# Layer 1's edge stage of a two-layer graph network: two chunks of edges per step instead of one

## The chip, the cores and the metric

The kernel runs on one core of a Trainium2 chip. The metric is the time of one execution on the device in microseconds (us). Below, TensorE, VectorE, ScalarE, GpSimd and SyncE are called by these names in prose; in the rows of the profile they are PE (with PEld for the loading of weights), DVE, ACT, POOL and SP.

## The reference

A graph of 625 nodes and 10,000 edges passes through two layers: graph attention (layer 0), then an equivariant message layer (layer 1). The change is in layer 1, and what it computes for the edges is, cut to its core (C = F = 128):

```
sj = xs[idx_j]                    # (edges, 128)      gathered scalars
vj = xv[idx_j]                    # (edges, 128, 3)   gathered vectors
Yv = Y1_SCALE * u                 # unit vector of the edge, 3 numbers
o0a, o0b = sj * Y0, einsum('efi,ei->ef', vj, Yv) / sqrt(3)
ova, ovb = sj[:, :, None] * Yv[:, None, :], vj * Y0
h = shifted_softplus(f_ij @ Wf1 + bf1)
W = (h @ Wf2 + bf2) * rcut_ij[:, None]
m_s = s2 * W[:, :2*F]             # s2 stacks o0a, o0b
m_v = v2 * W[:, 2*F:4*F, None]    # v2 stacks ova, ovb
agg = segment_sum([m_s, m_v], idx_i, num_segments=n)
```

Each edge so gives eight products of 128 columns: one from sj, three from sj times the unit vector, one from the dot product of vj and the unit vector, and three from vj. They are added up per destination node and then pass two small matrix products.

## The kernel before

**Stages.** Layer 0 and the filters W of layer 1 come first. The filters are stored in DRAM, scattered into slots sorted by destination tile (`slots_dram[1]`), and the gathered table `x_table` of the projected node features is written. Then comes the edge stage of layer 1, in two passes over CH = 84 chunks of 128 slots; the output projections end the kernel.

**First pass, one chunk c after the other.** SyncE loads slot c (518 columns: destination key, source index, unit vector, four filters) into one of WR = 32 buffers. GpSimd copies its key column into `keys` (L613) and gathers its 512 columns of node features into one of XR = 6 buffers `xg` (L616, an indirect DMA that may start once the buffer's last user has been read, semaphore `read_done`). VectorE then works, in this order: the products of sj with two filters (L1231, 256 columns, `t_done`), the second term of the dot product (L1234), the products of the chunk before with the vector filter for two vector components, kept for the second pass (`keep_vectors`, L1220, `read_done`), the third term (L1239), the one-hot matrix of the destinations (L1211, `oh3_done`), and the products of the dot product and the first vector component (L1243, `m_done`). ScalarE makes the first term of the dot product of chunk c+1 (`dot_first`, L799, `dot_a`) and then the three products with the unit vector of chunk c (L807, `tu_done`). TensorE adds the chunk into PSUM with the one-hot matrix as weights: 512 columns (L1551, after `tu_done` and `oh3_done`), then 256 columns (L1554, after `m_done`), which raises `agg1_mm`. A matmul of 32-bit data appears as two instructions in the trace.

**The rings.** The products lie in `M`, three chunks long (`c % 3`). A chunk's slot in `M` is taken by `dot_first(c)` on ScalarE and by L1231 on VectorE, and both wait for `agg1_mm` to reach c - 2, that is for TensorE to have finished chunk c - 3. The one-hots lie in `O`, four chunks long.

**Second pass.** VectorE makes the 84 one-hots again from `keys`, and TensorE multiplies them with the 256 kept columns (L1564). Kept vectors of chunks 0 to 51 have homes of their own, the others lie in their slot buffer.

**What sets the order.** Nothing is scheduled by a planner: each engine runs its instructions as the program lists them, and a waiting instruction holds all behind it on its engine.

## Time and profile before

| | us |
|---|---|
| time, median of 3 runs | 902.81 (901.81 to 903.49) |
| the profiled execution's own time | 906.6 |
| its span | 904.9 |
| TensorE busy | 702.9 (78%) |
| VectorE busy | 571.0 (63%) |
| GpSimd busy | 501.1 (55%) |
| ScalarE busy | 316.1 (35%) |

The span runs from the first to the last instruction of the profiled execution. The shares are means over stages with different limits. The granted clock of TensorE was 0.927 of full speed over the span; full speed is 2.4 GHz, and the lower level is half of it. The first pass of the edge stage lies between 684 and 836.5 us of the span, the second between 840 and 878 us.

### The profile page before, as it was taken

The numbers are of one execution on the slowest core, as the hardware profiler recorded it, in microseconds if no ns is written. First come the engines' busy times: TensorE is split into PE (matmuls) and PEld (weight loads), VectorE is DVE, ScalarE is ACT, GpSimd is POOL, SyncE is SP. The second block draws the span as 40 slices with busy tenths as digits, with TensorE's granted clock in tenths as the row PEclk, the third lists the DMA queues.
The fourth block names the chain that finished last, engine by engine and source line by source line (L and its number), as shares of the span: only waits on it lengthen the run. The fifth ranks groups of instructions, "written<-read, shape, count | busy, mean of one in ns | idle before, by whom it ended". The sixth has DMA issues, their size and how long they took to land.

```text
span 904.9 us, 10187 instructions
## 1 busy us (share of the span) xinstructions
PE 702.9 (78%) x2807; PEld 402.9 (45%) x2807; DVE 571.0 (63%) x1462; ACT 316.1 (35%) x706; POOL 501.1 (55%) x561
## 2 busy tenths in 40 slices
PE   0199885799988749999879998039946888888996
PEld 0166432455544425555447763014423333333785
DVE  7932635677664477898663233234417999999764
ACT  0124624577765640000232120000005676776012
POOL 5777776777775037777444445542417666675000
PEclk9999898799998969999989999559977999999999
DMA  8311984466679579866566777776489888743001
GB/s 271 75 5 41 330 231 120 94 170 163 157 201 338 151 218 355 255 187 182 165 190 159 200 214 194 192 193 170 109 275 378 292 290 299 242 142 100 1 1 58
DMA packets 101977, 167.59 MB, mean 185 GB/s; under 512 B 40700, under 2 KB 44614, under 8 KB 100672
## 3 DMA queue, kind: packets, MB, share of 16 engines
q1 hardware_dynamic: 60656, 96.17, 33.6%
q0 software_dynamic: 37616, 68.90, 28.6%
q10 hardware_dynamic: 3650, 1.87, 0.8%
q8 instruction: 25, 0.41, 0.2%
q14 instruction: 30, 0.25, 0.1%
HBM read 106.38 MB, written 60.31 MB: 184 GB/s over the span
## 4 chain that ended last, share of the span: by engine, by line
PE 29%; DVE 20%; DMA 20%; POOL 14%; issue 7%; SPq 5%; ACT 5%; ACTq 0%; DVEq 0%; POOLq 0%
POOL slots_dram L565 11%; PE PS L1463 8%; PE PS L1521 6%; DMA w_table<-WP 4%; DMA WP<-w_table 4%; PE PS L1564 4%; DMA slots_dram<-WP,pos 4%; PE PS L1316 3%; DVE ARENA L1243 3%; SPq L491 3%; DVE ARENA L1231 3%; DVE ARENA L1234 2%; DVE ARENA L1239 2%; POOL ARENA L616 2%; ACT WP L682 2%
## 5 line engine op out<-in xcount | busy, mean ns | idle before, releaser
L1551 PE MATMUL PS<-ARENA,O 128*128 128x512 f32 x168 | 94.4, 644 | 38.9 <-ACT ARENA L807 32.2
L565 POOL DMA_INDIRECT slots_dram<-BIG,pos x80 | 96.3, 1204 | 34.6 <-issue 28.2
L1316 PE MATMUL PS<-wf,WO 128*125 128x512 f32 x160 | 87.7, 656 | 15.5 <-ACT WP L682 14.1
L580 POOL DMA_INDIRECT logit<-s_table,gidx x88 | 84.0, 954 | 28.3 <-issue 26.5
L1463 PE MATMUL PS<-ARENA,O 128*128 128x512 f32 x176 | 97.1, 645 | 0.4 <-DVE ARENA L1131 0.4
L1068 DVE TENSOR_REDUCE MAXIMA<-PS 128x8 f32<-128x1024 f32 x44 | 53.9, 1224 | 50.0 <-PE PS L1396 47.5
L606 POOL DMA_INDIRECT slots_dram<-WP,pos x33 | 41.1, 1246 | 68.8 <-DVE WP L1120 53.0
L1521 PE MATMUL PS<-BIG,ARENA 128*128 128x512 f32 x160 | 72.0, 605 | 0.9 <-ACT ARENA L773 0.9
L682 ACT ACTIVATE WP<-PS,rcut 125x512 f32<-125x512 f32 x80 | 55.3, 691 | 48.2 <-PE PS L1316 27.3
L1499 PE MATMUL PS<-BIG 128*128 128x320 f32 x256 | 70.6, 439 | 1.6 <-ACT BIG L767 1.6
L616 POOL DMA_INDIRECT ARENA<-x_table,BIG x49 | 51.9, 1059 | 24.1 <-DVE BIG L1220 14.2
L601 POOL DMA_INDIRECT ARENA<-v_table,gidx x48 | 50.5, 1052 | 17.3 <-issue 10.1
L1499 PEld LDWEIGHTS PS<-BIG 128*128 128x128 f32 x256 | 49.4, 194 | 22.7 <-ACT BIG L767 2.0
L1120 DVE SCALAR_TENSOR_TENSOR WP<-brow,rcut,WP 125x512 f32<-125x512 f32 x33 | 24.2, 748 | 50.5 <-DMA WP<-w_table 50.4
L1551 PEld LDWEIGHTS PS<-ARENA,O 128*128 128x128 f32 x168 | 26.3, 191 | 66.5 <-issue 65.2
L1465 PEld LDWEIGHTS PS<-logit,O 128*128 128x128 f32 x176 | 34.0, 193 | 43.2 <-issue 43.2
L1554 PEld LDWEIGHTS PS<-ARENA,O 128*128 128x128 f32 x168 | 32.4, 193 | 41.3 <-issue 41.3
L606 POOL DMA_INDIRECT slots_dram<-MAXIMA,pos x23 | 28.7, 1248 | 39.4 <-DVE MAXIMA L1120 35.2
L1554 PE MATMUL PS<-ARENA,O 128*128 128x256 f32 x168 | 50.5, 382 | 0.0
L807 ACT ACTIVATE ARENA<-ARENA,BIG 128x128 f32<-128x128 f32 x147 | 47.9, 388 | 2.8 <-DVE ARENA L1231 2.6
L1521 PEld LDWEIGHTS PS<-BIG,ARENA 128*128 128x128 f32 x160 | 30.4, 195 | 36.5 <-issue 35.1
L1316 PEld LDWEIGHTS PS<-wf,WO 128*125 128x125 f32 x160 | 26.7, 197 | 36.2 <-ACT WP L682 19.0
(320 smaller groups left out, 1491.7 us busy)
## 6 DMA issues: line engine op xcount, KB each, us to landing
w_table<-WP SPq DMA_DIRECT2D x80, 224.0 KB
BIG<-slots_dram SPq DMA_DIRECT2D x49, 259.0 KB, 4.7
WP<-w_table SPq DMA_DIRECT2D x33, 226.6 KB
SLOTS<-w_table SPq DMA_DIRECT2D x24, 226.6 KB
MAXIMA<-w_table SPq DMA_DIRECT2D x23, 226.6 KB
BIG<-in_L_gnn_W_dram SPq DMA_DIRECT2D x16, 256.0 KB
s_table<-ARENA SPq DMA_DIRECT2D x3, 1280.0 KB, 9.4
s_table<-ARENA SPq DMA_DIRECT2D x3, 1220.0 KB, 9.6
```

The source lines that it names most:

```text
L565: pool.indirect_dma_start(out=slots_dram[0][:, :], out_offset=bass.IndirectOffsetOnAxis(ap=pos[:, 0, c:c + 1], axis=0), in_=pack[0][:, c, ...
L580: pool.indirect_dma_start(out=logit[:, c, :], out_offset=None, in_=s_table[:, :], in_offset=bass.IndirectOffsetOnAxis(ap=gidx[:, 2, c:c + ...
L606: pool.indirect_dma_start(out=slots_dram[1][:, :], out_offset=bass.IndirectOffsetOnAxis(ap=pos[:, 1, c:c + 1], axis=0), in_=stage[c % SR][ ...
L616: pool.indirect_dma_start(out=xg[:, c % XR, :, :].rearrange("p j f -> p (j f)"), out_offset=None, in_=x_table[:, :], in_offset=bass.Indire ...
L682: act.activation(w_st[c % WS][0:EP, :], bank[0:EP, :], ACT.Copy, scale=rcut[:, c:c + 1]).then_inc(S("job_sb"), 1)
L1068: dve.tensor_reduce(out=cmax[:, :, c], in_=pair(2 * (c % 2)).rearrange("p (h n) -> p h n", h=H), axis=X_AXIS, op=ALU.max).then_inc(S("max_ ...
L1316: ins = pe.matmul(bank[0:EP, :], hid[g % 2][:, j * EP:(j + 1) * EP], wf2[:, :], start=True, stop=True)
L1463: pe.matmul(PS[:, ds(tile, 1), :].rearrange("p a n -> p (a n)"), O[:, m, :], msgs[:, m, :], start=False, stop=False)
L1499: ins = pe.matmul(PS[:, 4 + 2 * (f % 2) + a, 0:NH], w1[:, k, f * P:(f + 1) * P], ht[:, k, a * NH:(a + 1) * NH], start=(k == 0), stop=(k == ...
L1521: ins = pe.matmul(PS[:, t, :], gelu_t[:, f, t * P:(t + 1) * P], w2[:, f, :], start=(f == 0), stop=(f == FT - 1))
L1551: pe.matmul(scatter_bank(tile), O[:, c % 4, :], M[:, c % 3, 0:4, :].rearrange("p m f -> p (m f)"), start=False, stop=False)
L1554: pe.matmul(scatter_half(tile), O[:, c % 4, :], M[:, c % 3, 4:6, :].rearrange("p m f -> p (m f)"), start=False, stop=False).then_inc(S("ag ...
```

## The change

The unit of the first pass is now a pair q of chunks (2q and 2q+1).

- `M` is four chunks long, used as two pairs (`m_pair(q)`, index q % 2). `xg` keeps its six buffers, used as three pairs. Slot buffers and the homes of the kept vectors lie in adjacent pairs, so that one access pattern covers two chunks.
- VectorE: one instruction for two chunks in the products of sj (now L1248, 512 columns), in the kept vectors (L1240, 512 columns), in the last products (L1263, 512 columns) and in the one-hots (L1232, 256 columns). The one-hot compares with a key from which the tile's offset has been subtracted, and this subtraction is now made by GpSimd (L630, two columns at once). The two terms of the dot product stay one instruction per chunk (L1252, L1258), since their scalar is per chunk.
- ScalarE: `dots_first(q)` makes the first terms of two chunks (L818), the unit-vector products are six per pair (L828); `tu_done` still rises per chunk.
- Semaphores: `read_done`, `keyed`, `t_done`, `m_done` and `oh3_done` rise once per pair. `agg1_mm` rises per chunk, and `dots_first(q)` and L1248 wait for it to reach 2(q - 1).
- TensorE: the same matmuls in the same order (now L1571, L1574, and in the second pass L1584). SyncE loads the same slots, waiting once per pair.

```diff
-        M = carve(3 * 7 * C).rearrange("p (w m f) -> p w m f", w=3, m=7)
+        M = carve(4 * 7 * C).rearrange("p (w m f) -> p w m f", w=4, m=7)
...
+        def m_pair(q):
+            return M[:, 2 * (q % 2):2 * (q % 2) + 2, :, :]
+        def x_pair(q):
+            return xg[:, 2 * q % XR:2 * q % XR + 2, :, :]
...
             for c in range(CH):
-                pool.wait_ge(*w_landed(c))
-                pool.tensor_copy(out=keys[:, c:c + 1], in_=w_buf(c)[:, 0:1]).then_inc(S("keyed"), 1)
-                if c >= XR:
-                    pool.wait_ge(S("read_done"), c - XR + 1)
+                if c % 2 == 0:
+                    pool.wait_ge(*w_landed(c + 1))
+                    pool.tensor_tensor(out=keys[:, c:c + 2], in0=w_pair(c // 2)[:, :, 0], in1=local[:, 1, c:c + 2],
+                                       op=ALU.subtract).then_inc(S("keyed"), 1)
+                    if c >= XR:
+                        pool.wait_ge(S("read_done"), (c - XR) // 2 + 1)
                 pool.indirect_dma_start(
...
-            def dot_first(c):
-
-                act.wait_ge(*x_landed(c))
-                if c >= 3:
-                    act.wait_ge(S("agg1_mm"), c - 2)
-                act.activation(M[:, c % 3, 4, :], xg[:, c % XR, 1, :], ACT.Copy, scale=unit(c, 0)).then_inc(S("dot_a"), 1)
-
-            dot_first(0)
-            for c in range(CH):
-                if c + 1 < CH:
-                    dot_first(c + 1)
-                act.wait_ge(S("t_done"), c + 1)
-                for i in range(3):
-                    ins = act.activation(M[:, c % 3, 1 + i, :], M[:, c % 3, 6, :], ACT.Copy, scale=unit(c, i))
-                ins.then_inc(S("tu_done"), 1)
+            def dots_first(q):
+
+                act.wait_ge(*x_landed(2 * q + 1))
+                if q >= 2:
+                    act.wait_ge(S("agg1_mm"), 2 * (q - 1))
+                for z in range(2):
+                    ins = act.activation(m_pair(q)[:, z, 4, :], x_pair(q)[:, z, 1, :], ACT.Copy, scale=unit(2 * q + z, 0))
+                ins.then_inc(S("dot_a"), 1)
+
+            dots_first(0)
+            for q in range(CH // 2):
+                if q + 1 < CH // 2:
+                    dots_first(q + 1)
+                act.wait_ge(S("t_done"), q + 1)
+                for z in range(2):
+                    for i in range(3):
+                        ins = act.activation(m_pair(q)[:, z, 1 + i, :], m_pair(q)[:, z, 6, :], ACT.Copy, scale=unit(2 * q + z, i))
+                    ins.then_inc(S("tu_done"), 1)
...
+            def pair_hots(q):
+
+                dve.tensor_tensor(out=O[:, 2 * (q % 2):2 * (q % 2) + 2, :],
+                                  in0=iota_n[:, :].unsqueeze(1).to_broadcast([P, 2, P]),
+                                  in1=keys[:, 2 * q:2 * q + 2].unsqueeze(2).to_broadcast([P, 2, P]),
+                                  op=ALU.is_equal).then_inc(S("oh3_done"), 1)
...
+            for q in range(CH // 2):
+                W, x, m = filters(q), x_pair(q), m_pair(q)
+                dve.wait_ge(*x_landed(2 * q + 1))
+                if q >= 2:
+                    dve.wait_ge(S("agg1_mm"), 2 * (q - 1))
+                dve.tensor_tensor(out=m[:, :, 0:7:6, :], in0=W[:, :, 0, :, :], in1=x[:, :, 0:1, :].to_broadcast([P, 2, 2, C]),
+                                  op=ALU.mult).then_inc(S("t_done"), 1)
...
-            for c in range(4, CH):
-                dve.wait_ge(S("agg2_mm"), c - 3)
-                one_hot(c, keys[:, c:c + 1])
+            for q in range(2, CH // 2):
+                dve.wait_ge(S("agg2_mm"), 2 * (q - 1))
+                pair_hots(q)
```

On ScalarE the edge stage reads, from its second chunk on, before (`ARENA` holds `M` and `xg`; `WO`, `HN` and `H` are homes of slot buffers; `agg1_mm` in brackets is the wait for TensorE):

```order
L799 ACTIVATE ARENA<-ARENA,WO 128x128 [waits x_in1]
L807 ACTIVATE ARENA<-ARENA,WO 128x128 [waits t_done]
L807 ACTIVATE ARENA<-ARENA,WO 128x128 x2
L799 ACTIVATE ARENA<-ARENA,HN 128x128 [waits agg1_mm,x_in1]
L807 ACTIVATE ARENA<-ARENA,WO 128x128 [waits t_done]
L807 ACTIVATE ARENA<-ARENA,WO 128x128 x2
L799 ACTIVATE ARENA<-ARENA,HN 128x128 [waits agg1_mm,x_in2]
```

and now, from its first pair on:

```order
L818 ACTIVATE ARENA<-ARENA,WO 128x128 [waits x_in0]
L818 ACTIVATE ARENA<-ARENA,WO 128x128
L818 ACTIVATE ARENA<-ARENA,HN 128x128 [waits x_in1]
L818 ACTIVATE ARENA<-ARENA,HN 128x128
L828 ACTIVATE ARENA<-ARENA,WO 128x128 [waits t_done]
L828 ACTIVATE ARENA<-ARENA,WO 128x128 x5
L818 ACTIVATE ARENA<-ARENA,HN 128x128 [waits agg1_mm,x_in2]
L818 ACTIVATE ARENA<-ARENA,HN 128x128
L828 ACTIVATE ARENA<-ARENA,HN 128x128 [waits t_done]
```

The wait for TensorE stood ahead of the one first product of chunk c+1, with the three unit-vector products of chunk c behind it. It now stands ahead of the two first products of pair q+1, with the six unit-vector products of pair q behind them.

On VectorE one chunk reads before (`O` are the one-hots, `BIG` here a home of kept vectors and slot buffers):

```order
L1231 TENSOR_TENSOR ARENA<-HN,ARENA 128x2x128 [waits agg1_mm,x_in1]
L1234 SCALAR_TENSOR_TENSOR ARENA<-ARENA,HN 128x128 [waits dot_a]
L1220 TENSOR_TENSOR BIG<-ARENA,WO 128x256 [waits m_done]
L1239 SCALAR_TENSOR_TENSOR ARENA<-ARENA,HN 128x128 [waits dot]
L1211 TENSOR_SCALAR O<-iota_n,local,HN 128x128
L1243 TENSOR_TENSOR ARENA<-HN,ARENA 128x256 [waits dot]
```

and a pair of chunks now:

```order
L1248 TENSOR_TENSOR ARENA<-HN,ARENA 128x2x2x128 [waits agg1_mm,x_in2]
L1252 SCALAR_TENSOR_TENSOR ARENA<-ARENA,HN 128x128 [waits dot_a]
L1252 SCALAR_TENSOR_TENSOR ARENA<-ARENA,HN 128x128
L1240 TENSOR_TENSOR BIG<-ARENA,HN 128x512 [waits m_done]
L1258 SCALAR_TENSOR_TENSOR ARENA<-ARENA,HN 128x128 [waits dot]
L1258 SCALAR_TENSOR_TENSOR ARENA<-ARENA,HN 128x128
L1232 TENSOR_TENSOR O<-iota_n,keys 128x256 [waits keyed]
L1263 TENSOR_TENSOR ARENA<-HN,ARENA 128x2x256 [waits dot]
```

Twelve instructions for two chunks have become eight; the order of the kinds of work is the same.

## Rows read from the trace of the kernel before

**Rows 1.** Windows: busy time and count by engine, TensorE's granted clock, DMA share, GB/s.

```profile
697.00:807.00 110.00, 92.32 (x250) 42.51 (x249) 110.00 (x368) 79.03 (x248) 75.05 (x124) 1.00 0.81 265
842.00:878.00 36.00, 35.52 (x164) 30.54 (x163) 27.50 (x81) 0.00 (x0) 0.00 (x0) 1.00 0.00 1
```

**Rows 2.** Timeline of VectorE, one chunk: start, duration, line, [idle before].

```profile
763.31 0.41 DVE L1231 TENSOR_TENSOR ARENA<-BIG,ARENA 128x256 f32<-128x256 f32 x1
...
763.65 0.34 DVE L1234 SCALAR_TENSOR_TENSOR ARENA<-ARENA,BIG 128x128 f32<-128x128 f32 x1
...
763.91 0.41 DVE L1220 TENSOR_TENSOR ARENA<-ARENA,BIG 128x256 f32<-128x256 f32 x1
764.25 0.34 DVE L1239 SCALAR_TENSOR_TENSOR ARENA<-ARENA,BIG 128x128 f32<-128x128 f32 x1
...
764.51 0.34 DVE L1211 TENSOR_SCALAR O<-iota_n,local,BIG 128x128 f32<-128x128 f32 x1
...
764.77 0.41 DVE L1243 TENSOR_TENSOR ARENA<-BIG,ARENA 128x256 f32<-128x256 f32 x1
765.11 0.41 DVE L1231 TENSOR_TENSOR ARENA<-BIG,ARENA 128x256 f32<-128x256 f32 x1
```

**Rows 3.** Timeline, TensorE's matmuls of one chunk after a wait and the next.

```profile
760.39 1.12 PE L1551 MATMUL PS<-ARENA,O 128*128 128x512 f32 x2 [0.92 <-ACT ARENA L807]
...
761.35 0.59 PE L1554 MATMUL PS<-ARENA,O 128*128 128x256 f32 x2
...
761.78 1.02 PE L1551 MATMUL PS<-ARENA,O 128*128 128x512 f32 x2
...
762.64 0.60 PE L1554 MATMUL PS<-ARENA,O 128*128 128x256 f32 x2
```

**Rows 4.** Timeline, ScalarE released by TensorE, both engines.

```profile
794.81 0.59 PE L1554 MATMUL PS<-ARENA,O 128*128 128x256 f32 x2
...
795.50 0.40 ACT L799 ACTIVATE ARENA<-ARENA,WP 128x128 f32<-128x128 f32 x1 [0.21 <-PE PS L1554]
```

**Rows 5.** Timeline, the first chunks: ScalarE's five products, then TensorE.

```profile
684.18 0.69 ACT L799 ACTIVATE ARENA<-ARENA,WO 128x128 f32<-128x128 f32 x2 [18.90 <-DMA ARENA<-x_table,WO]
...
684.78 0.97 ACT L807 ACTIVATE ARENA<-ARENA,WO 128x128 f32<-128x128 f32 x3
...
685.90 2.07 PE L1551 MATMUL PS<-ARENA,O 128*128 128x512 f32 x2 [15.49 <-ACT ARENA L807]
...
686.66 0.40 ACT L799 ACTIVATE ARENA<-ARENA,WO 128x128 f32<-128x128 f32 x1 [0.91 <-DMA ARENA<-x_table,HN]
...
688.61 1.88 PE L1551 MATMUL PS<-ARENA,O 128*128 128x512 f32 x2
```

**Rows 6.** Timeline, gathers on GpSimd, and ScalarE released by one.

```profile
680.27 0.97 POOL L616 DMA_INDIRECT ARENA<-x_table,HN  x1 [0.15 <-issue]
...
681.59 0.98 POOL L616 DMA_INDIRECT ARENA<-x_table,HN  x1 [0.15 <-issue]
...
753.82 0.97 POOL L616 DMA_INDIRECT ARENA<-x_table,BIG  x1 [0.57 <-DVE ARENA L1220]
...
758.97 0.40 ACT L799 ACTIVATE ARENA<-ARENA,H 128x128 f32<-128x128 f32 x1 [1.41 <-DMA ARENA<-x_table,BIG]
...
764.60 0.97 POOL L616 DMA_INDIRECT ARENA<-x_table,BIG  x1 [0.57 <-DVE ARENA L1220]
```

**Rows 7.** Windows of the same columns, for the granted clock.

```profile
680.00:690.00 10.00, 4.10 (x6) 2.18 (x7) 5.77 (x19) 3.93 (x13) 6.21 (x11) 0.50 1.04 390
690.00:700.00 10.00, 8.48 (x25) 4.10 (x24) 9.99 (x34) 7.20 (x24) 7.58 (x12) 0.98 1.01 371
110.00:120.00 10.00, 5.01 (x32) 2.75 (x32) 6.47 (x6) 6.49 (x6) 8.17 (x7) 1.00 1.00 314
160.00:170.00 10.00, 6.21 (x27) 3.42 (x28) 4.59 (x18) 3.29 (x9) 7.56 (x9) 0.60 0.15 26
```

**Rows 8.** Timeline, the end of the first pass and the start of the second.

```profile
836.67 1.89 PE L1433 MATMUL PS<-zero_w 128*128 128x512 bf16 x8
...
840.23 1.88 DVE L1253 COPY ARENA<-PS 128x512 f32<-128x512 f32 x3
842.03 3.30 DVE L1211 TENSOR_SCALAR O<-iota_n,local,keys 128x128 f32<-128x128 f32 x9
...
842.52 2.85 PE L1564 MATMUL PS<-BIG,O 128*128 128x256 f32 x12 [0.44 <-DVE O L1211]
```

**Rows 9.** The chain that ended last, the second pass.

```profile
842.52 34.80 PE PS L1564 x160
```

More of the change, by code:

```diff
@@ L231, in gnn_two_layer_kernel @@
         assert H * PAIRS <= SW
-        kept += [MAXIMA[:, n * 2 * C:(n + 1) * 2 * C] for n in range(2 * SW // (2 * C))]
+        KEPT = sb("KEPT", [P, 2 * 2 * C])
+        kept_pairs = [home[:, n * 4 * C:(n + 1) * 4 * C].rearrange("p (z i f) -> p z i f", z=2, i=2) for home in
+                      (PART2, ARENA[:, AGG_END:], MAXIMA[:, :], KEPT[:, :]) for n in range(home.shape[1] // (4 * C))]
         stage = [home[:, n * SW:(n + 1) * SW] for home, count in
@@ L355, in w_buf @@
         def w_buf(c):
-            return w_homes[c % WR]
+            return w_pairs[c % WR // 2][:, c % 2, :]
         def w_landed(c):
@@ L499, in _ @@
             for c in range(CH):
-                if c >= WR:
-                    sp.wait_ge(S("read_done"), c - WR + 1)
-                    sp.wait_ge(S("agg1_mm"), c - WR + 1)
-                    sp.wait_ge(S("keyed"), c - WR + 1)
+                if c >= WR and c % 2 == 0:
+                    sp.wait_ge(S("read_done"), (c - WR) // 2 + 1)
+                    sp.wait_ge(S("agg1_mm"), c - WR + 2)
+                    sp.wait_ge(S("keyed"), (c - WR) // 2 + 1)
                 sp.dma_start(w_buf(c), slots_dram[1][c * P:(c + 1) * P, :]).then_inc(S(f"w_in{c % WR // 8}"), 16)
@@ L1206, in _ @@
             tile_projected(NT - 1)
-            def one_hot(c, key):
-                dve.tensor_scalar(O[:, c % 4, :], iota_n[:, :], local[:, 1, c:c + 1], key, ALU.add, ALU.is_equal).then_inc(S("oh3_done"), 1)
-            def filters(c):
-                return w_part(c).rearrange("p (b f a) -> p a b f", b=2, a=2)
-            def keep_vectors(c):
-                dve.wait_ge(S("m_done"), c + 1)
-                dve.tensor_tensor(out=vector_kept(c), in0=xg[:, c % XR, 2:4, :],
-                                  in1=filters(c)[:, 1, 1:2, :].to_broadcast([P, 2, C]), op=ALU.mult).then_inc(S("read_done"), 1)
@@ L1245, in _, with keep_vectors @@
-            keep_vectors(CH - 1)
+            def pair_hots(q):
[3 more added lines that the diff above has]
+                                  op=ALU.is_equal).then_inc(S("oh3_done"), 1)
+            def keep_vectors(q):
+                dve.wait_ge(S("m_done"), q + 1)
+                dve.tensor_tensor(out=vectors_kept(q), in0=x_pair(q)[:, :, 2:4, :],
+                                  in1=filters(q)[:, :, 1, 1:2, :].to_broadcast([P, 2, 2, C]), op=ALU.mult).then_inc(S("read_done"), 1)
@@ new lines, in _ @@
+            for q in range(CH // 2):
[5 more added lines that the diff above has]
+                                  op=ALU.mult).then_inc(S("t_done"), 1)
+                dve.wait_ge(S("dot_a"), q + 1)
+                for z in range(2):
+                    dve.scalar_tensor_tensor(out=m[:, z, 4, :], in0=x[:, z, 2, :], scalar=unit(2 * q + z, 1), in1=m[:, z, 4, :],
+                                             op0=ALU.mult, op1=ALU.add).then_inc(S("dot"), 1)
+                if q:
+                    keep_vectors(q - 1)
+                dve.wait_ge(S("dot"), 4 * q + 2)
+                for z in range(2):
+                    dve.scalar_tensor_tensor(out=x[:, z, 0, :], in0=x[:, z, 3, :], scalar=unit(2 * q + z, 2), in1=m[:, z, 4, :],
+                                             op0=ALU.mult, op1=ALU.add).then_inc(S("dot"), 1)
+                dve.wait_ge(S("keyed"), q + 1)
+                pair_hots(q)
+                dve.wait_ge(S("dot"), 4 * q + 4)
+                dve.tensor_tensor(out=m[:, :, 4:6, :], in0=W[:, :, 1, :, :], in1=x[:, :, 0:2, :], op=ALU.mult
+                                  ).then_inc(S("m_done"), 1)
@@ L1246, in _ @@
+            keep_vectors(CH // 2 - 1)
             dve.wait_ge(S("agg1_closed"), 1)
@@ L1248, in _ @@
                             ).then_inc(S("agg1_half"), 1)
-            dve.wait_ge(S("keyed"), CH)
-            for c in range(4):
-                one_hot(c, keys[:, c:c + 1])
+            for q in range(2):
+                pair_hots(q)
             for t in range(0, NT, 2):
```

61 lines of the change are left out of this document (21 added, 40 removed).

## The prediction

> **What bounds the kernel now.** I read the windows of the two passes first, then the timeline of VectorE, TensorE, ScalarE and GpSimd over a few chunks, then the chain of waits. From 697 to 807 us VectorE is busy in all of 110 us, TensorE in 92, ScalarE in 79, GpSimd in 75 [rows 1]. One chunk on VectorE is six instructions without a gap: the 256-column ones hold it for 0.34 us from start to start, the 128-column ones for 0.26, so 3 x 0.34 + 3 x 0.26 = 1.80 us from one L1231 to the next [rows 2]. VectorE sets the pace of the first pass, 84 x 1.80 = 151 us. In the second pass it is TensorE: 160 matmuls in 34.80 us, 0.2175 each, 0.87 per pair of chunks [rows 9].
>
> The reader is to see one more thing, because it does not cost anything yet. ScalarE's first product for a chunk waits for TensorE: the matmuls end at 794.81 + 0.59 = 795.40, and L799 starts at 795.50, released by them [rows 4]. This is the ring of `M`: slots come free only when TensorE has read them. Behind that L799 stand, on ScalarE's own queue, the three products for which TensorE waits next.
>
> **The change on VectorE.** A pair is three 512-column instructions, four of 128 columns and one of 256. No row shows a 512-column product from SBUF. Its step lies between 0.34 (columns free) and 0.68 (nothing gained); the nearest row is three 512-column copies in 1.88 us, (1.88 - 0.07) / 3 = 0.60 each, where 0.07 is the tail by which an instruction's duration exceeds its step (0.41 to 0.34) [rows 2, 8]. I take 0.60, so 3 x 0.60 + 4 x 0.26 + 0.34 = 3.18 us per pair instead of 3.60. If VectorE still set the pace, that would be 42 x 0.42 = 17.6 us less.
>
> **The change in the ring of M.** Before, three slots of one chunk: ScalarE may take chunk c when TensorE has finished chunk c - 3. Now two slots of a pair: `dots_first(q+1)` may start when TensorE has finished pair q - 1. On ScalarE, in program order, comes `dots_first(q+1)`, and only then the six unit-vector products of pair q. And TensorE cannot begin pair q without the first three of these. So TensorE's work on pair q begins only after pair q - 1 is finished, two products for pair q + 1 are made and three for pair q: a closed loop with one pair in it, in which TensorE and ScalarE take turns. Before, the same loop had two chunks in flight and took at most (1.55 + 0.10 + 4 products of about 0.3 + 0.15) / 2 = 1.5 us per chunk, hidden under VectorE's 1.80. Its price now, for one pair:
>
> - TensorE: first chunk after a wait 761.35 - 760.39 = 0.96 us for the 512 columns, 0.43 for the 256; second chunk, flowing, 0.86, and the last two matmuls take 0.59 to their end. Sum 2.84 [rows 3]; 2.94 if the second chunk starts like the first.
> - TensorE's end to ScalarE's start: 0.10 [rows 4].
> - ScalarE: two first products and three unit-vector products. This very sequence stands once in the trace, from 684.18 to 684.78 + 0.97 = 685.75: 1.57 us [rows 5].
> - ScalarE's end to TensorE's start: 685.90 - 685.75 = 0.15 [rows 5].
>
> The sum is 4.66 us per pair (4.76 with the upper value) against 3.60 before. VectorE's 3.18 us lie beside it: L1248 of pair q may start at the end of pair q - 2, is held for the first products (dot_a) to about 0.85 us after that end, and L1263 of the pair ends near 3.6, while TensorE wants it at 4.66 + 1.82 = 6.5. VectorE will idle in every pair. GpSimd needs about 0.25 + 2 x 1.0 us per pair, also beside it; SyncE's loads are issued for a pair 16 pairs ahead and are not asked for. If only ScalarE's two extra products were off this loop it would still be 4.1.
>
> **The gathers** have six buffers as before, but are now released by pairs. `read_done` comes with L1240, in the iteration of the next pair: first products to 0.85, two times 0.26, then 0.68, so about 2.05 us after TensorE's end of a pair. GpSimd starts 0.27 later (764.60 against L1220's end at 764.32), the second gather about 1.0 after that. A gather took 758.97 - 753.82 = 5.15 us from its start to the release of ScalarE [rows 2, 6]. Sum 8.5 us, against two periods of 9.3: hidden by 0.8. In the opening, where the DMA share is 1.04, the second pair took 686.66 - 680.27 = 6.4 us [rows 5 to 7]; with that the sum is 9.75 and the period 4.9 instead of 4.66.
>
> **The sum for the first pass**, against the profiled execution. The first gathers land as before. The second pair of gathers follows with two key operations less before it (each 681.59 - 680.27 - 0.97 = 0.35), less some gap between gathers: about 0.5 earlier, 686.2 instead of 686.66. `dots_first(1)` now stands ahead of the first unit-vector products, so TensorE starts pair 0 at 686.2 + 1.57 + 0.15 = 687.9 instead of 685.90. The clock is at its lower level then (0.50 in 680 to 690) and a chunk takes 688.61 - 685.90 = 2.71; before, it reached the upper level four to five us after the first matmul (0.98 in 690 to 700) [rows 5, 7]. I take 5.1 us for pair 0: it ends at 693.0, pair 1 starts at 694.8, and after 39 periods pair 40 starts at 694.8 + 39 x 4.66 = 876.5. The last pair has no first products ahead of it and follows without a wait: 2.68 + 2.58 us for both, end at 881.8, where the closing matmuls begin. They began at 836.67 [rows 8]. The first pass grows by 45.1 us (by 49 with 4.76).
>
> **The second pass.** Two pairs of one-hots instead of four single ones stand ahead of the copies (0.68 for 1.04), the first pair after them is 0.07 longer: 0.3 us less. In the steady part VectorE may make pair q when TensorE has finished pair q - 2: 0.37 for the last matmul, 0.10, 0.41 for the instruction, 0.15 to TensorE are 1.03, while TensorE needs the result 0.22 + 0.87 = 1.09 after that matmul's start, or some 0.15 sooner where the weights are to be loaded ahead. So between 0 and 0.1 to 0.14 us per pair, 0 to 5 us over 40 pairs; I take 1, since by the matmul's own start it is covered. The pass changes by +0.7.
>
> Together 45.8 us: 906.6 becomes 952.4 for a profiled execution, and the median of 902.8 (3.8 below the profiled one) becomes 948.6, rounded to 949. Its own range is 943 to 958: period 4.6 to 4.8, second pass 0 to 5.
>
> **Rivals.**
>
> *VectorE stays the bound (faster).* The loop of TensorE and ScalarE would have to close in under 3.18 us; then 902.8 - 17.6 = 885. For it speaks that VectorE has no gap at all today [rows 1]. Against it: TensorE's 2.84 alone leaves 0.34 for five products that took 1.57. It decides only if ScalarE is not held by TensorE, and rows 4 show that it is. Chance 0.03; with a loop near 3.6 and thus no change 0.01. The Trainium skill, VectorE: DVE Perf Modes, section on the TRN2 errata, says that operations from SBUF pay a fixed latency each and advises tiles of at least 512 elements; the steps of 0.34 and 0.26 agree with it, and by that rule alone the change would give the 885.
>
> *The gathers close later than the loop.* Two gathers in a row instead of spaced, each slower: if they take 6.4 us all the time instead of 5.15, the period is 4.9 and the sum 39 x 0.24 = 9 us more, 958. For it: the bursts. Against it: the traffic per us falls by a fifth. Chance 0.10.
>
> *TensorE's clock falls.* TensorE will be busy in 2.84 of 4.66 us, 61%. The rows show 5.01 of 10 us busy at a clock of 1.00, and 6.21 of 10 at 0.60 [rows 7], so the trace shows both. At the lower level a pair takes 2 x 2.71 + 0.2 = 5.6 us and the period is 7.4; were it so for a quarter of the pairs, 10 x 2.8 = 28 us more, 977; for all, near 1060. The Trainium skill, TensorE: Matmul & The Clock Gate, section on the HAM clock gate, says that the array's clock is halved when the engine has been idle and so speaks against any change that makes TensorE wait; the 0.50 after its rest agrees. Chance 0.08.
>
> *The pairs do not do what they say*, because a broadcast over two dimensions makes the 512-column products no cheaper than two of 256. Then VectorE takes 3.6 us per pair and the loop hides it all the same: 949 again, so this is part of the forecast.
>
> **Numbers.** Forecast 0.78, gathers 0.10, clock 0.08, VectorE-bound 0.03, no change 0.01. The range runs from 938 (period 4.4) to 966, which takes in the gathers and leaves out the clock and the fast case. Faster by over 0.2% (about what a measurement of this kernel can tell) 0.03, within 0.2% 0.01, slower 0.96.
>
> **What would show it.** Right: starts of pairs on TensorE 4.6 to 4.8 us apart; L818 released by TensorE (L1574) nearly each time; TensorE's L1571 released by ScalarE's L828, with about 1.8 us idle per pair, some 75 us in all; VectorE idle over 50 us in the pass, and its 512-column instructions 0.68 long. Wrong: no idle time on VectorE, or L818 released by gathers throughout, or a granted clock well below 1.00 in the steady part.

## The result, and the profile after

The changed kernel takes 959.94 us (median of 4 runs, 954.37 to 966.38) against 903.15 before; the ratio is 1.0628, with a 95% interval of 1.0557 to 1.0698. The forecast was 949 us, the range 938 to 966. So it is slower, as forecast, and by 57 us where 46 were forecast. The profiled execution took 966.4 us, 59.8 more than that of before. It was the slowest of the four; the profiled execution of before (906.6) lay above its median too.

The page after, the span and the busy time of the engines:

```profile
span 964.6 us, 9821 instructions
PE 706.6 (73%) x2801; PEld 407.2 (42%) x2807; DVE 550.3 (57%) x1252; ACT 310.4 (32%) x706; POOL 524.8 (54%) x519
```

VectorE has 21 us less to do than before, as the change meant it to have, and the span is 60 us longer. Who waited for whom in the first pass (engine and line of the waiting instruction, its releaser, us in total, times, longest):

```profile
PE PS L1571 <- ACT ARENA L828: 94.6, 41, 18.0
ACT ARENA L818 <- PE PS L1574: 72.1, 28, 4.7
DVE ARENA L1248 <- PE PS L1574: 45.8, 28, 3.7
ACT ARENA L818 <- DMA ARENA<-x_table,BIG: 22.6, 9, 2.9
```

TensorE waits for ScalarE and ScalarE for TensorE: the first two rows are one loop. VectorE, which had no gap before [rows 1], waits for TensorE too. The fourth row is the part that the forecast had taken for hidden. One turn of the loop in the timeline of the kernel after:

```profile
775.70 1.12 PE L1571 MATMUL PS<-ARENA,O 128*128 128x512 f32 x2 [1.81 <-ACT ARENA L828]
...
777.95 0.59 PE L1574 MATMUL PS<-ARENA,O 128*128 128x256 f32 x2
...
778.64 0.69 ACT L818 ACTIVATE ARENA<-ARENA,HN 128x128 f32<-128x128 f32 x2 [2.21 <-PE PS L1574]
...
779.24 1.85 ACT L828 ACTIVATE ARENA<-ARENA,HN 128x128 f32<-128x128 f32 x6
...
780.36 1.12 PE L1571 MATMUL PS<-ARENA,O 128*128 128x512 f32 x2 [1.81 <-ACT ARENA L828]
```

From 775.70 to 780.36 are 4.66 us. TensorE ends at 777.95 + 0.59 = 778.54, ScalarE starts 0.10 later, TensorE starts again 1.72 us after that. These are the terms of the forecast's sum, which it had read from [rows 3 to 5].

**Where the 60 us are.** The first products of the pass start at 686.32 instead of 684.18 (+2.1, which lies ahead of the pass). The pass itself, from there up to the closing matmuls at 896.65, takes 210.3 us instead of 152.5 (+57.8; the forecast had +45.1). The second pass and what follows to 937.7 take 41.1 instead of 41.3 us. The rest is the same. The 2.1 us are small beside the spread of that start: in the traces of the other kernels below it lies anywhere between 672.5 and 682.4 us.

In the pass, pair 1 starts at 697.83 and pair 40 at 891.17 on TensorE: 193.3 us for 39 periods where 39 x 4.66 = 181.7 were forecast. By the starts of L818, 22 of the periods are 4.65 or 4.66 us, and the excess is in two kinds of pairs. In 12 periods L818 was released by a gather, 0.1 to 0.7 us late, 4.1 us in all. In 5 others, each directly behind such a period, TensorE ran partly at its lower clock; they took 5.9 to 6.4 us, 7.7 us more than five regular ones. One of each, gathers and issue first (GpSimd, VectorE, ScalarE):

```profile
776.21 2.03 POOL L634 DMA_INDIRECT ARENA<-x_table,H  x1 [2.59 <-DVE ARENA L1240]
...
776.71 0.68 DVE L1263 TENSOR_TENSOR ARENA<-HN,ARENA 128x512 f32<-128x512 f32 x1
...
778.54 0.94 POOL L634 DMA_INDIRECT ARENA<-x_table,H  x1 [0.30 <-issue]
...
783.74 0.69 ACT L818 ACTIVATE ARENA<-ARENA,H 128x128 f32<-128x128 f32 x2 [2.65 <-DMA ARENA<-x_table,H]
```

The first gather of a pair is issued in 2.03 us, not in the 0.97 of before [rows 6], and its issue ends at 778.24, 0.85 after the end of VectorE's L1263 (777.39). The second gather starts 0.30 us after that, 2.33 us after the first, and the pair has landed 5.2 us after the second's start. A pair at the lower clock, on TensorE and ScalarE, and the windows of this stretch and of the quiet last part of the pass (columns as in [rows 1]):

```profile
714.62 1.83 PE L1571 MATMUL PS<-ARENA,O 128*128 128x512 f32 x2
...
716.98 0.69 ACT L818 ACTIVATE ARENA<-ARENA,BIG 128x128 f32<-128x128 f32 x2 [3.90 <-PE PS L1574]
```

```profile
710.00:716.00 6.00, 4.07 (x8) 1.99 (x8) 3.38 (x8) 2.45 (x8) 4.08 (x5) 0.74 0.64 197
833.00:890.00 57.00, 34.61 (x99) 17.34 (x97) 40.95 (x97) 29.90 (x98) 36.75 (x35) 1.00 0.38 111
```

The two matmul instructions of 512 columns take 1.83 us there instead of 1.02, and ScalarE waits 3.90 us instead of 2.21. From 833 us on, where no slots are loaded any more, every pair takes 4.65 us at a clock of 1.00.

### The profile page after: what moved, and what is told of

Same layout as the page of the kernel before. It is cut to its first block, busy times and chain, and to the rows that moved or that the text cites. A ratio compares the mean times of both kernels' runs of the same rounds, so it can differ in the third digit from the quotient of the medians.

```text
span 964.6 us, 9821 instructions
## 1 busy us (share of the span) xinstructions
PE 706.6 (73%) x2801; PEld 407.2 (42%) x2807; DVE 550.3 (57%) x1252; ACT 310.4 (32%) x706; POOL 524.8 (54%) x519
## 4 chain that ended last, share of the span: by engine, by line
PE 42%; DMA 24%; DVE 11%; ACT 9%; SPq 5%; POOL 4%; issue 4%; ACTq 0%; DVEq 0%
PE PS L1483 7%; PE PS L1571 6%; PE PS L1541 5%; DMA w_table<-WP 4%; DMA ARENA<-x_table,BIG 4%; PE PS L1367 4%; DMA slots_dram<-WP,pos 4%; PE PS L1584 4%; PE PS L1336 4%; DMA WP<-w_table 3%; SPq L507 3%; PE PS L1574 3%; POOL ARENA L634 2%; ACT ARENA L828 2%; ACT ARENA L818 2%
## 5 line engine op out<-in xcount | busy, mean ns | idle before, releaser
L1571 PE MATMUL PS<-ARENA,O 128*128 128x512 f32 x168 | 97.0, 661 | 94.6 <-ACT ARENA L828 94.6
L634 POOL DMA_INDIRECT ARENA<-x_table,BIG x50 | 74.3, 1487 | 42.6 <-DVE BIG L1240 21.7
L1571 PEld LDWEIGHTS PS<-ARENA,O 128*128 128x128 f32 x168 | 30.2, 199 | 114.9 <-issue 112.2
L1574 PE MATMUL PS<-ARENA,O 128*128 128x256 f32 x168 | 53.6, 403 | 0.0
L1574 PEld LDWEIGHTS PS<-ARENA,O 128*128 128x128 f32 x168 | 34.3, 204 | 44.6 <-issue 44.6
L828 ACT ACTIVATE ARENA<-ARENA,BIG 128x128 f32<-128x128 f32 x150 | 46.1, 386 | 0.0
L1232 DVE TENSOR_TENSOR O<-iota_n,keys 128x256 f32<-128x256 f32 x84 | 35.2, 420 | 17.3 <-PE PS L1584 17.3
```

The costliest lines, as they stand in the source:

```text
L634: pool.indirect_dma_start(out=xg[:, c % XR, :, :].rearrange("p j f -> p (j f)"), out_offset=None, in_=x_table[:, :], in_offset=bass.Indire ...
L828: ins = act.activation(m_pair(q)[:, z, 1 + i, :], m_pair(q)[:, z, 6, :], ACT.Copy, scale=unit(2 * q + z, i))
L1571: pe.matmul(scatter_bank(tile), O[:, c % 4, :], M[:, c % 4, 0:4, :].rearrange("p m f -> p (m f)"), start=False, stop=False)
L1574: pe.matmul(scatter_half(tile), O[:, c % 4, :], M[:, c % 4, 4:6, :].rearrange("p m f -> p (m f)"), start=False, stop=False).then_inc(S("ag ...
```

## The experiments

Three things are to be told apart: the loop of TensorE and ScalarE through `M`, the loop of the gathers behind it, and the cost of the paired instructions themselves. Ratios are to the kernel before the change, run on the same chip, whose median lay between 898.6 and 901.3 us in these runs. The runs used several chips, so a difference between two of them is safer by the ratios than by the times. Periods are means over TensorE's pairs 1 to 40, unless a row or another engine is named.

### The loop alone, in the kernel before

```diff
-                if c >= 3:
-                    act.wait_ge(S("agg1_mm"), c - 2)
-                act.activation(M[:, c % 3, 4, :], xg[:, c % XR, 1, :], ACT.Copy, scale=unit(c, 0)).then_inc(S("dot_a"), 1)
+                if c >= 2:
+                    act.wait_ge(S("agg1_mm"), c - 1)
+                act.activation(M[:, c % 2, 4, :], xg[:, c % XR, 1, :], ACT.Copy, scale=unit(c, 0)).then_inc(S("dot_a"), 1)
```

VectorE's wait is changed in the same way, and every `c % 3` of `M` becomes `c % 2`.

> The kernel before the change with one edit: M holds two chunks instead of three, no pairs anywhere. Theory (a ring of two units, with ScalarE's first product of the next unit ahead of the unit-vector products of this one, lets TensorE and ScalarE only take turns): one turn is 1.55 us on TensorE, 0.10, 0.30 + 0.97 us on ScalarE, 0.15: 3.07 us per chunk instead of 1.80, 84 x 1.27 = 107 us more, about 1010 us, up to 1060 if TensorE's clock falls at 50% busy. Rival (the loss of the changed kernel has its cause in the paired instructions): no more than 20 us over 903.

Measured: 1009.43 us, ratio 1.1226 (1.1171 to 1.1282). One turn:

```profile
769.89 1.12 PE L1551 MATMUL PS<-ARENA,O 128*128 128x512 f32 x2 [1.52 <-ACT ARENA L807]
...
771.54 0.40 ACT L799 ACTIVATE ARENA<-ARENA,BIG 128x128 f32<-128x128 f32 x1 [1.79 <-PE PS L1554]
...
772.97 1.12 PE L1551 MATMUL PS<-ARENA,O 128*128 128x512 f32 x2 [1.52 <-ACT ARENA L807]
```

The period is 3.08 us where 3.07 were worked out. A ring of two units with ScalarE's order is enough to make this loop, without any pair. The feared fall of the clock did not come: this kernel's window from 697 to 830 us has TensorE busy in 67.44 of 133 us at 1.00.

### ScalarE's order in the changed kernel

```diff
             for q in range(CH // 2):
-                if q + 1 < CH // 2:
-                    dots_first(q + 1)
                 act.wait_ge(S("t_done"), q + 1)
                 for z in range(2):
                     for i in range(3):
                         ins = act.activation(m_pair(q)[:, z, 1 + i, :], m_pair(q)[:, z, 6, :], ACT.Copy, scale=unit(2 * q + z, i))
                     ins.then_inc(S("tu_done"), 1)
+                if q + 1 < CH // 2:
+                    dots_first(q + 1)
```

> From the changed kernel (960 us). ScalarE makes the six unit-vector products of pair q before the first products of pair q+1, so TensorE's pair q no longer waits behind a product that waits for TensorE's pair q-1. Theory 1 (the loop of TensorE and ScalarE sets 4.65 us per pair, and right behind it stands the loop of the gathers): the wait of TensorE for ScalarE shrinks, but then the gathers set the pace. From L1248 of a pair 1.8 us to the end of the kept vectors, the first gather then ends 0.85 us after VectorE falls idle (3.3 us), 0.3 more, 5.2 us for the second gather: 9.6 us for two periods, 4.8 us per pair against 4.96 on average now. Time about 950 to 955 us, ScalarE's L818 released by gathers nearly every time. Theory 2 (the loop of TensorE and ScalarE is the only thing that holds the pass): VectorE sets 3.2 us per pair, about 887 us.

Measured: 922.77 us, ratio 1.028 (1.0207 to 1.0354), 37 us less than the changed kernel (31 by the ratios), and inside neither theory's time. The waits of TensorE and of ScalarE now:

```profile
776.95 1.12 PE L1571 MATMUL PS<-ARENA,O 128*128 128x512 f32 x2 [1.06 <-DVE O L1232]
...
778.03 0.69 ACT L818 ACTIVATE ARENA<-ARENA,BIG 128x128 f32<-128x128 f32 x2 [1.58 <-DMA ARENA<-x_table,BIG]
```

TensorE no longer waits for ScalarE but for VectorE's one-hots (L1232). Gathers released VectorE in 33 of 40 pairs, as the first theory had it, but the pace is 4.19 us per pair and not 4.8: these gathers landed sooner, for example 3.5 us after the start of the second (774.54 to 778.03) instead of 5.2. The loop of the gathers is there; the length expected for it was too long by 0.6 us per pair.

### Three pairs in M

```diff
-        M = carve(4 * 7 * C).rearrange("p (w m f) -> p w m f", w=4, m=7)
+        M = carve(6 * 7 * C).rearrange("p (w m f) -> p w m f", w=6, m=7)
-                if q >= 2:
-                    act.wait_ge(S("agg1_mm"), 2 * (q - 1))
+                if q >= 3:
+                    act.wait_ge(S("agg1_mm"), 2 * (q - 2))
```

> From the changed kernel (960 us). M holds three pairs instead of two (four kept pairs move to tensors that are no longer in use), ScalarE's order stays; the waits for TensorE are for the pair three back, and the one-hots, whose ring stays at two pairs, wait for the pair two back. Theory 1 (two loops, gathers right behind): the loop of TensorE and ScalarE has two pairs in flight and could run at 2.3 us per pair, the gathers set about 4.8 us per pair, time 950 to 955 us. Theory 2 (only the ring of M): VectorE sets about 3.2 us per pair, about 887 us.

Measured: 940.78 us, ratio 1.0452 (1.0369 to 1.0535), below the 950 to 955 expected, a mean of 4.52 us per pair. ScalarE was released by gathers, no longer by TensorE. But ScalarE's order is still the old one, so a late gather of pair q + 1 holds back the unit-vector products of pair q, and TensorE with them: 4.52 instead of 4.19. The granted clock was 0.88 between 697 and 830 us, with TensorE busy in 94.49 of 133 us.

### One-hots one by one

```diff
-                dve.wait_ge(S("keyed"), q + 1)
-                pair_hots(q)
+                for z in range(2):
+                    ins = dve.tensor_scalar(O[:, 2 * (q % 2) + z, :], iota_n[:, :], local[:, 1, 2 * q + z:2 * q + z + 1],
+                                            w_buf(2 * q + z)[:, 0:1], ALU.add, ALU.is_equal)
+                ins.then_inc(S("oh3_done"), 1)
```

> From the changed kernel (960 us). In the first pass the one-hots are made as before by one instruction per chunk with a scalar key (one tensor input, 0.26 us each, 0.18 us more per pair on VectorE), all else in pairs. Theory (the first gather of each pair takes 2.03 us to issue instead of 0.97 because it waits while VectorE runs instructions with two tensor inputs, and the one-hot with one tensor input was the gap in which it could go on): the first gather takes 1.0 to 1.5 us, the about 13 pairs that waited for gathers (up to 0.7 us each) mostly no longer do, 3 to 6 us less, 954 to 957 us. Rival (the issue time has nothing to do with the one-hot's form): 2.03 us and 960 us as before.

Measured: 945.68 us, ratio 1.0499 (1.0429 to 1.0569). VectorE and GpSimd:

```profile
776.84 0.61 DVE L1258 SCALAR_TENSOR_TENSOR ARENA<-ARENA,H 128x128 f32<-128x128 f32 x2
...
777.19 1.10 POOL L634 DMA_INDIRECT ARENA<-x_table,BIG  x1 [2.08 <-DVE ARENA L1240]
777.36 0.60 DVE L1261 TENSOR_SCALAR O<-iota_n,local,H 128x128 f32<-128x128 f32 x2
...
777.88 0.68 DVE L1265 TENSOR_TENSOR ARENA<-H,ARENA 128x512 f32<-128x512 f32 x1
```

More work for VectorE, and a faster kernel. The issue takes 1.10 us instead of 2.03 and ends 0.84 after VectorE's L1258 (777.45), which stands ahead of the one-hots, instead of 0.85 after L1263. Every period from the second pair on is 4.65 or 4.66 us, none released by a gather, none at the lower clock. That is the forecast's period, in every pair. The gain is more than the 3 to 6 us that were expected, because the pairs at the lower clock went as well. The earlier issue is not all that changed for the gathers. While slots are loaded, the second gather also lands sooner after its start, in 3.95 us (median of pairs 4 to 25) where the changed kernel has 5.04. From L1248 to the landing it is 7.6 us instead of 9.6, and only 0.93 of these 2.0 us are the first gather's issue. Why the landing itself is quicker is not shown.

### A fourth pair of gather buffers in the changed kernel

```diff
-    XR = 6
+    XR = 8
```

Two kept pairs move to `brow`, which is no longer in use then.

> The changed kernel with one edit: four pairs of gather buffers instead of three (two kept pairs move to a tensor that is no longer in use). The first gather of a pair still takes 2.03 us to issue. Theory (the late issue costs time only through gathers that land after TensorE's end of a pair, and TensorE's lower clock only comes where a wait was made longer by that): every pair takes 4.65 us, no pair at the lower clock after the opening, 944 to 949 us as with single one-hots. Rival (the lower clock comes from the 60% busy TensorE itself): pairs of 5.9 to 6.4 us remain, 952 us or more.

Measured: 947.92 us, ratio 1.0491 (1.0435 to 1.0547). The issue of the first gather is as slow as in the changed kernel, on GpSimd:

```profile
773.33 2.03 POOL L638 DMA_INDIRECT ARENA<-x_table,BIG  x1 [1.09 <-DVE ARENA L1244]
775.66 0.94 POOL L638 DMA_INDIRECT ARENA<-x_table,BIG  x1 [0.30 <-issue]
```

and yet every period is 4.65 or 4.66. So two unlike edits, an earlier issue and a further buffer, give the same 1.049 to 1.050. What the changed kernel lost beyond the loop, 1.3 to 1.4% or some 12 us, was lost through gathers that landed late, the pairs at the lower clock behind them included. The rival of this run falls: between 697 and 830 us TensorE was busy in 80.90 us here and in 81.61 in the changed kernel, and the clock was 1.00 here and 0.94 there.

### TensorE kept busy

```diff
                           start=False, stop=False).then_inc(S("agg1_mm"), 1)
+                if c % 2:
+                    for n in range(6):
+                        pe.matmul(PS[:, 5 + n % 3, :], zeros_l, zeros_r, start=False, stop=False)
```

> From the changed kernel (960 us). Behind each pair TensorE runs six more matmuls of zeros (bf16, 512 columns, 0.21 us each, 1.3 us), added to banks whose sums they don't change, in the 1.8 us in which it waits for ScalarE. Theory (the difference between 4.65 and the mean of 4.96 us per pair comes from pairs that ran at TensorE's lower clock, 5.9 to 6.4 us long, and these come from the idle time): no more pair is over 5.5 us, granted clock 1.00 in the pass, 6 to 10 us less: 950 to 954 us. Rival (the lower clock does not follow from the idle time, or the fillers hold up the chain): no change, or longer by up to 1.3 us per pair (up to 1010 us).

Measured: 955.04 us, ratio 1.0611 (1.0544 to 1.0679). As a time this can't be told from the changed kernel, and it lies just above the 950 to 954 us expected. The windows of this kernel, and then of the changed one, can:

```profile
697.00:830.00 133.00, 113.70 (x387) 55.81 (x386) 91.77 (x219) 66.18 (x217) 89.34 (x83) 1.00 0.65 206
```

```profile
697.00:830.00 133.00, 81.61 (x208) 40.35 (x208) 87.74 (x210) 63.79 (x210) 84.43 (x78) 0.94 0.67 207
```

No period after the opening is over 5.4 us, and the clock is 1.00. The gathers are still late (the longest period is 5.32 us). So the pairs at the lower clock go when TensorE's idle time is filled; the gathers' lateness stays, and is its own.

### Two-input one-hots in the kernel before

```diff
-                dve.tensor_scalar(O[:, c % 4, :], iota_n[:, :], local[:, 1, c:c + 1], key, ALU.add, ALU.is_equal)
+                dve.tensor_tensor(out=O[:, c % 4, :], in0=iota_n[:, :], in1=keys[:, c:c + 1].to_broadcast([P, P]),
+                                  op=ALU.is_equal)
```

GpSimd subtracts the tile's offset from the key where it had copied it, and VectorE waits for `keyed` before each one-hot.

> The kernel before the change with one edit: the one-hots are made by an instruction with two tensor inputs (the iota and the key column, from which GpSimd has subtracted the tile's offset), chunk by chunk, so VectorE runs nothing but instructions with two tensor inputs in the first pass. Theory (a gather's issue waits while such instructions run): the issue no longer finds a gap as long as VectorE is busy, gathers go out late, VectorE comes to wait for them, L616 takes well over 1.0 us on average, and the pass gets longer by 15 to 60 us: 920 to 960 us. Rival: the issue is not touched, the one-hot is 0.06 us shorter, 898 to 903 us.

Measured: 904.63 us, ratio 1.0039 (0.9989 to 1.0089), far below the theory's 920 us. GpSimd does get in between the instructions of a VectorE that has no gap: from 721 to 732 us, for example, VectorE waits for nothing, and gathers are issued in 1.24 to 1.25 us, one in 1.70. Of the 84 issues, 41 take about 1.25 us, 8 take 1.70 and most others about 1.0, where 73 took about 1.0 and 11 took 1.44 before. GpSimd's own small subtraction takes 0.2 to 0.3 us in most chunks, and once far more, with a long wait of VectorE behind it:

```profile
795.44 3.79 POOL L613 TENSOR_TENSOR keys<-HN,local 128x1 f32<-128x1 f32 x1
...
804.76 0.42 DVE L1233 TENSOR_TENSOR ARENA<-HN,ARENA 128x256 f32<-128x256 f32 x1 [2.45 <-DMA ARENA<-x_table,HN]
```

The rival falls as well, though its time nearly fits. A chunk of VectorE takes 1.73 us instead of 1.80, but VectorE now waits for gathers nine times in the pass, 7.6 us in all, and four times for TensorE, 2.2 us, where it never waited before. From the first L1233 to the last are 156.6 us; for before these were 149.3. The times agree only because this profiled execution entered the pass 8.1 us earlier.

What stands is that VectorE's instructions delay GpSimd's, by an amount that depends on what runs at that moment, and that this makes gathers late. Which kinds hold it and which let it through is left open.

### Both edits, and an earlier release

First the edit of ScalarE's order and the one of the one-hots, both as shown above, together in the changed kernel:

> The changed kernel with both edits: ScalarE's unit-vector products of pair q ahead of the first products of pair q+1, and single one-hots with a scalar key in the first pass. Theory (with the loop of TensorE and ScalarE open, the gathers' loop sets the pace, and the late issue of the first gather is half a us of each period of it): 4.1 us per pair with the first edit alone become about 3.6 to 3.7, VectorE's own 3.36 is not reached; about 900 to 908 us against 901 to 903 before the change. Rival (the two edits remove everything that held the pass): 3.36 us per pair, about 892 us. Rival (the gathers themselves are slow, their issue does not matter): 4.1 us per pair, about 922 us.

Measured: 911.29 us, ratio 1.014 (1.0097 to 1.0183), 3.90 us per pair on average; 20 of 40 pairs were released by gathers, the others took 3.50 us. Better than each edit alone, but neither the theory's 3.6 to 3.7 us and 900 to 908 us nor VectorE's own 3.36. The next run changes the order on VectorE and what a gather waits for:

```diff
                                   op=ALU.mult).then_inc(S("t_done"), 1)
+                single_hot(q, 0)
                 dve.wait_ge(S("dot_a"), q + 1)
...
-                if q:
-                    keep_vectors(q - 1)
+                dve.wait_ge(S("t_done"), q + 1)
+                dve.tensor_tensor(out=vectors_kept(q), in0=x_pair(q)[:, :, 2:4, :],
+                                  in1=filters(q)[:, :, 1, 1:2, :].to_broadcast([P, 2, 2, C]), op=ALU.mult).then_inc(S("read_done"), 1)
+                single_hot(q, 1)
                 dve.wait_ge(S("dot"), 4 * q + 2)
...
                         pool.wait_ge(S("read_done"), (c - XR) // 2 + 1)
+                        pool.wait_ge(S("m_done"), (c - XR) // 2 + 1)
```

> As the run before it, and VectorE's order within a pair is new: products of sj, one-hot 1, second terms, kept vectors of this pair (not of the pair before), one-hot 2, third terms, last products; the gather buffers of a pair are released at the end of its own last products, 1.8 us earlier than in the middle of the next pair, and the one-hots lie where the two gathers are to be issued. Theory (gathers' loop): from the release 0.27 us, then the first gather goes on at one-hot 1, the second at one-hot 2, 2.0 us into the next pair, and lands 4 to 5 us later, 6.2 to 7 us into it where 6.7 are to be had: VectorE sets the pace with 3.36 to 3.5 us per pair, 42 x 0.1 to 0.24 = 4 to 10 us less than the kernel before the change: 892 to 899 us. Rival (landing times do not allow it): no better than the run before it, 900 to 908 us.

In this run the kept vectors of the last 16 pairs overwrite filters that the last products still read, so it computes other products there; its time stands for the order of the work. Measured: 902.25 us, ratio 1.0034 (1.0002 to 1.0067): better than the run before it, but above the theory's 892 to 899 us and inside the rival's 900 to 908. VectorE took 3.49 us per pair where no gather was late, as the theory had it, but 9 pairs still were released by gathers, all while slots were also being loaded, and two of these took 5.0 us.

### The version that beats both kernels

From the kernel of the last run: four pairs of gather buffers instead of three, one-hot 2 moved behind the third terms, and the kept vectors of the last pairs put into the half of their filters that is no longer read:

```diff
-    XR = 6
+    XR = 8
...
-            return w_pair(q)[:, :, W1:W1 + 2 * C].rearrange("p z (i f) -> p z i f", i=2)
+            return filters(q)[:, :, 0]
...
-                single_hot(q, 1)
                 dve.wait_ge(S("dot"), 4 * q + 2)
...
+                single_hot(q, 1)
                 dve.wait_ge(S("dot"), 4 * q + 4)
```

> The order of the early-release run, with four pairs of gather buffers instead of three (two kept pairs move to a tensor that is no longer in use), the kept vectors of the last 16 pairs written into the already used half of their filters, and one-hot 2 between the third terms and the last products, where it covers a wait. Theory (behind the loop of TensorE and ScalarE there is only the gathers' loop, and behind that VectorE): with a fourth pair of buffers the gathers have 3.4 us more and are never waited for; VectorE runs 3 x 0.60 + 6 x 0.26 = 3.36 us per pair without gaps, 42 x 0.24 = 10 us less than the 3.60 before the change, 0.987 to 0.992 of the kernel before: 888 to 893 us. Rival (the transfers themselves cannot go faster in the first half, where slots are loaded too, 0.78 MB per pair beside 3.4 us): 3.5 to 3.7 us there, 0.995 to 1.0 of the kernel before.

And the same with the paired one-hots in place of the two single ones:

```diff
-                single_hot(q, 0)
...
-                single_hot(q, 1)
+                dve.wait_ge(S("keyed"), q + 1)
+                pair_hots(q)
```

> The same with the paired one-hot of the changed kernel in the first pass, one instruction with two tensor inputs. Theory (only VectorE bounds, and the late issue of gathers is covered by the fourth pair of buffers): 3.18 us per pair, 7.6 us less than the run with single one-hots. Rival (VectorE, never idle and running only instructions with two tensor inputs, keeps GpSimd from issuing gathers, as the 2.03 us of the changed kernel suggest): gathers late, 3.6 us per pair or more, 8 us or more slower than the run with single one-hots, L634 over 1.5 us on average.

Measured: 889.35 us, ratio 0.9896 (0.9854 to 0.9938), with single one-hots, every pair 3.37 us on VectorE from the third on; and 884.66 us, ratio 0.9844 (0.9805 to 0.9882), with paired ones, 3.24 us per pair on average. VectorE in the latter, with GpSimd beside it:

```profile
771.50 0.68 DVE L1258 TENSOR_TENSOR ARENA<-BIG,ARENA 128x512 f32<-128x512 f32 x1
771.58 1.42 POOL L639 DMA_INDIRECT ARENA<-x_table,WO  x1 [0.30 <-issue]
...
773.79 0.41 DVE L1237 TENSOR_TENSOR O<-iota_n,keys 128x256 f32<-128x256 f32 x1
774.12 0.68 DVE L1274 TENSOR_TENSOR ARENA<-BIG,ARENA 128x512 f32<-128x512 f32 x1
...
774.72 0.68 DVE L1258 TENSOR_TENSOR ARENA<-WP,ARENA 128x512 f32<-128x512 f32 x1
```

One step of 512 columns is 774.72 - 774.12 = 0.60 us, one of 256 is 0.33: the prices of the forecast. Here, with the buffers to cover it, the paired one-hot is the better form by the periods (the intervals of the two ratios overlap), against the rival of the second run. In the changed kernel it was the worse one.

### The fastest version with ScalarE's old order

The kernel of 884.66 us, with the one edit of ScalarE's order taken back:

```diff
             for q in range(CH // 2):
+                if q + 1 < CH // 2:
+                    dots_first(q + 1)
                 act.wait_ge(S("t_done"), q + 1)
...
-                if q + 1 < CH // 2:
-                    dots_first(q + 1)
```

> The fastest version (four pairs of gather buffers, early release, paired one-hots) with ScalarE's order put back to that of the changed kernel: first products of pair q+1 ahead of the unit-vector products of pair q. Theory (this order with a ring of two pairs closes the loop of TensorE and ScalarE whatever else is done): 4.65 us per pair again, in every pair, 42 x 1.43 = 60 us over the fastest version, about 943 to 948 us. Rival (the gathers' late landing was half of the loss, the order matters only with it): under 3.8 us per pair, under 910 us.

Measured: 948.12 us, ratio 1.0521 (1.0475 to 1.0568). The longest waits:

```profile
ACT ARENA L823 <- PE PS L1585: 79.5, 36, 2.2
...
PE PS L1582 <- ACT ARENA L833: 65.3, 36, 1.8
```

4.65 us in every pair again. This closes the case for the loop. Where the gathers are covered, the place of `dots_first` in ScalarE's order is worth 63 us of 885 (61 by the ratios); in the changed kernel, with the gathers' loop behind it, it was worth 31 to 37.

## Why the prediction was right, and where it was not

- **The loop of TensorE and ScalarE: shown.** Worked out as 4.66 us per pair, found as 4.65 to 4.66 where nothing else disturbed. It was built alone in the kernel before (3.08 for 3.07), and taken out of and put back into an otherwise unchanged kernel (ratio 0.9844 and 1.0521).
- **VectorE's prices: right, one of them with luck.** 0.60, 0.34 and 0.26 us gave 3.18 us for a pair; 3.24 with no other bound near, and 3.37 for 3.36 with single one-hots. The 0.60 was read from copies out of PSUM [rows 8], another instruction with another source, and no row said that a product from SBUF would have the same step. The faster rival's 885 us came out as 884.66, but only with the loop opened and the gathers' loop lengthened, and the match is closer than the mechanism: on its own chip that kernel gains 13.9 us (898.57 to 884.66), where 17.6 were worked out.
- **The gathers: this step missed.** The forecast took "the second gather about 1.0 after" the start of the first, from a trace in which an issue takes 0.97 us, and so had the gathers "hidden by 0.8". In the new order of VectorE the first issue takes 2.03 us, and with the 0.30 behind it, for which the sum had nothing, the second gather comes 2.33 after the first. From the L1248 of one pair (774.00) to the landing for the pair two further on (783.74) are 9.7 us, where 9.3 are to be had. The price was that of an instruction in its old neighbourhood. 12 pairs were late, by 4.1 us together. The rival on the gathers asked whether the transfers would be slower than 5.15 us; in the changed kernel they took 5.04 (median while slots are loaded), and it was the issue. But 5.04 is itself no constant: it was 3.95 with single one-hots, and about 3.5 once no slots were loaded.
- **The clock: right that it can fall, wrong as a rival apart from the rest.** After the opening it fell for 5 of 42 pairs, each behind a late gather, 7.7 us together, while the loop's own regular wait of 1.8 us did not bring it down. Seven of the twelve late pairs had no such fall behind them, and which ones do is left open. The Trainium skill, TensorE: Matmul & The Clock Gate, section on the HAM clock gate, says that the clock is halved after TensorE has been idle. The trace agrees in that it fell only behind a pair whose wait was longer than the regular one, and never in the kernel in which TensorE was kept busy; the even waits of 1.8 us here, and those of 1.5 us with two chunks in `M`, left it at 1.00.
- **The opening.** Pair 1 was expected 10.6 us after the first products and came 11.5 us after them. The second pair's gathers landed 2.6 us behind the first's where 2.0 were taken, and from the start of pair 0 on TensorE to that of pair 1 were 7.2 us where 6.9 were taken.
- **The second pass** was to grow by 0.7 us and shrank by 0.3: the steady part took 35.04 us for 160 matmuls instead of 34.80, at the lower end of the 0 to 5.
- The sum: 45.1 forecast for the first pass, 57.8 measured; of the 12.7 between them 11.6 are the late gathers and the lower clock behind them.

## What to carry to other kernels

When two engines hand a ring of buffers to each other, follow the queue of each through one turn of the ring: with two units, an instruction for the next unit that waits for the other engine, ahead of what that engine waits for, makes them take turns. Merging two units into one instruction halves the number of units in flight in the same memory, for every ring it touches, so price each ring's loop anew: products, gathers and one-hots apart. And put the waiting instruction last: here a swap of two blocks in one queue decided over more than all the instructions saved (61 us against 14).

## What the runs showed of the hardware

- The issue of an indirect gather on GpSimd took 0.97, 1.10, 1.25, 1.42, 1.70 or 2.03 us (up to 2.63 with three pairs in `M`) for a transfer of the same size. In the changed kernel the first gather of every pair from the fourth on took 2.02 or 2.03 us and ended 0.84 to 0.85 us after the end of VectorE's L1263. The Trainium skill, SBUF — State Buffer, section Who interferes with whom, says that VectorE instructions with two inputs in SBUF contend with GpSimd instructions that read SBUF. The indices of the gather lie in SBUF, in the slot buffer, and the fall from 2.03 to 1.10 us with one-input one-hots agrees with it; the run with two-input one-hots shows that GpSimd is not shut out while VectorE is busy.
- The granted clock between 697 and 830 us did not go with how much TensorE worked there: it was 1.00 in the kernel with two chunks in `M` (67.44 us busy, even turns of 3.08 us) and 0.88 in the one with three pairs in it (94.49 us busy, with uneven waits for gathers).
